# Mixing Fourier modes: a product of 128 columns made as two of 64 on the halves of the array

## The diff under test

A product becomes two. Product j takes the two mode rows 2j and 2j + 1: 64 columns of ft as the stationary operand, 64 columns of wt as the moving one, and it writes partitions 64j to 64j + 63 of the same place in PSUM. The result of a quarter takes 2 * C columns for each x instead of 4 * C, and the copies read accordingly. All blocks that are kept are computed as before; of those that are thrown away, half are no longer computed.

```diff
-        bank = [ps(f"bank{i}", [P, XQ, T * C]) for i in range(2)]
+        bank = [ps(f"bank{i}", [P, XQ, 2 * C]) for i in range(2)]
...
                 for x in range(XQ):
                     kx = n % NQ * XQ + x
-                    last = nc.tensor.matmul(bank[n % 2][:, x, :].rearrange("p (t o) -> p t o", t=T),
-                                            ft[:, kx].rearrange("p t g b -> p (t g b)"), wt[k % 2][:, :, kx * C:(kx + 1) * C],
-                                            start=True, stop=True)
+                    for j in range(2):
+                        rows = slice(2 * j, 2 * j + 2)
+                        last = nc.tensor.matmul(bank[n % 2][64 * j:64 * j + 64, x, :].rearrange("p (t o) -> p t o", t=2),
+                                                ft[:, kx, rows].rearrange("p t g b -> p (t g b)"), wt[k % 2][:, rows, kx * C:(kx + 1) * C],
+                                                start=True, stop=True)
...
-                last = copy(to[k % 2][p, :, quarter(n)], bank[n % 2][p, :, t * C:(t + 1) * C].rearrange("p x o -> p o x"))
+                last = copy(to[k % 2][p, :, quarter(n)], bank[n % 2][p, :, t % 2 * C:(t % 2 + 1) * C].rearrange("p x o -> p o x"))
```

## The program it belongs to

```python
def _L1_conv_ref(x, weight, bias):
    ...
    X = dht2d(x)
    Xr = flip_periodic(X)
    ...
    Xc = X[:, :, sl_h, sl_w]          # 64 x 64 modes
    Xrc = Xr[:, :, sl_h, sl_w]
    kernel = weight                   # [32, 32, 64, 64]
    kernel_rev = flip_periodic(weight)
    x_even = (Xc + Xrc) * 0.5
    x_odd = (Xc - Xrc) * 0.5
    total = jnp.einsum('bixy,ioxy->boxy', x_even, kernel) + jnp.einsum('bixy,ioxy->boxy', x_odd, kernel_rev)
    ...
x = x + _L0_conv_ref(_gn(x), ...)
x = x + _L1_conv_ref(_gn(x), ...)
```

## Where the time went without the edit

| what | value |
|---|---|
| median of 3 runs | 4566.07 us (4565.12 to 4571.3) |
| the profiled execution's own time | 4565.17 us |
| its span in the trace | 4563.3 us |
| mean granted TensorE clock of the span | 0.984 |
| TensorE busy over the span | 4290.7 us (94%) |
| first and last start of a mixing matmul | 3725.8 and 3862.6 us |
| mixing matmuls: records, median of one | 1024, 275 ns |
| TensorE idle before them, until the weights landed | 23.3 us, 10 times |
| DMA share from 3726 to 3743 us | 0.33 |

### One profiled run, no edit

The page is one execution under the profiler, slowest core; times in us unless marked ns, Lnnn a source line. Parts: engine busy times, 40 slices in busy tenths (PEclk is TensorE's granted clock), DMA queues, the critical chain, the costliest instruction groups (busy, mean ns, idle before and its releaser), DMA issues. The chain is left out here.

```text
span 4563.3 us, 121171 instructions
## 1 busy us (share of the span) xinstructions
PE 4290.7 (94%) x40114; PEld 2692.3 (59%) x40114; DVE 2746.9 (60%) x4426; ACT 3289.3 (72%) x6225; POOL 1805.4 (40%) x2099
## 2 busy tenths in 40 slices
PE   4999999999999999999999999999578877999999
PEld 2555555555555555555555555555477777888887
DVE  4555555565555655555555555655589965665555
ACT  3888888888888888888888888888588876333333
POOL 4465564655556465564655556465200000000000
PEclk9999999999999999999999999999799988999999
DMA  5877787787787777877787787777899978999999
GB/s 145 195 186 182 192 199 179 187 196 179 182 194 185 193 186 183 194 198 177 186 194 181 182 195 185 193 184 184 285 353 344 345 278 347 396 404 408 407 405 386
DMA packets 676836, 1092.21 MB, mean 239 GB/s; under 512 B 117521, under 2 KB 548401, under 8 KB 616561
## 3 DMA queue, kind: packets, MB, share of 16 engines
q1 hardware_dynamic: 675952, 1090.82, 83.0%
q10 hardware_dynamic: 768, 0.26, 0.0%
HBM read 763.44 MB, written 327.43 MB: 239 GB/s over the span
## 5 line engine op out<-in xcount | busy, mean ns | idle before, releaser
L370 PE MATMUL bank<-ring_B,w_now 128*64 128x512 f16 (+1 forms) x14283 | 3081.2, 376 | 50.3 <-ACT ring_B L312 23.9
L370 PE MATMUL bank<-ring_A,w_now 128*64 128x512 f16 (+1 forms) x14283 | 3081.8, 376 | 0.0
L370 PEld LDWEIGHTS bank<-ring_B,w_now 128*64 128x64 f16 x14283 | 1541.9, 109 | 1477.6 <-issue 45.3
L370 PEld LDWEIGHTS bank<-ring_A,w_now 128*64 128x64 f16 x14283 | 1541.7, 109 | 26.1
L593 DVE SCALAR_TENSOR_TENSOR ring_A<-bank,ring_A 128x512 f16<-128x512 f32 (+1 forms) x1027 | 696.6, 678 | 1125.1 <-ACT ring_A L438 1112.8
L308 ACT COPY ring_B<-ring_A 64x516 f32<-64x516 f32 x1590 | 988.2, 622 | 517.0 <-DVE ring_A L593 434.1
L310 ACT COPY ring_B<-ring_A 64x516 f32<-64x516 f32 x1059 | 658.5, 622 | 12.2
L743 POOL TENSOR_TENSOR ring_A<-xn,ring_A 128x512 f16<-128x512 f32 x515 | 582.7, 1131 | 94.5 <-POOL xn L741 93.9
L438 ACT ACTIVATE ring_A<-bank 128x512 f16<-128x512 f32 (+1 forms) x1027 | 598.3, 583 | 18.8 <-PE bank L370 14.5
L1469 DVE SCALAR_TENSOR_TENSOR i_ot<-i_ob,i_bias_bc,i_xt 128x512 f32<-128x512 f32 x512 | 363.7, 747 | 288.2 <-DMA i_xt<-x 177.3
L1414 PE MATMUL i_ob<-i_back,i_u 128*128 128x256 f32 x2048 | 528.3, 380 | 7.7 <-ACT i_u L1440 4.4
(11 more groups left out here) (160 smaller groups left out, 4459.9 us busy)
## 6 DMA issues: line engine op xcount, KB each, us to landing
f_xt<-x SPq DMA_DIRECT2D x128, 1024.0 KB, 7.1
i_xt<-x SPq DMA_DIRECT2D x128, 1024.0 KB, 16.2
out<-i_ot SPq DMA_DIRECT2D x128, 1024.0 KB, 14.1
st_in_A<-in_x SPq DMA_DIRECT2D x65, 1024.0 KB, 7.4
st_in_B<-in_x SPq DMA_DIRECT2D x65, 1024.0 KB, 7.7
x_in_A<-in_x SPq DMA_DIRECT2D x324, 192.0 KB, 3.9
res_A<-in_x SPq DMA_DIRECT2D x324, 192.0 KB, 5.2
res_B<-in_x SPq DMA_DIRECT2D x324, 192.0 KB, 5.0
```

The lines of the kernel that those rows point to most:

```text
L370: last = nc.tensor.matmul(dst[64 * half:64 * half + 64, 0:nb * IMG], w_now[n][:, w, 64 * dx:64 * dx + 64], r[side][:, kind, s0:s0 + nb, dx ...
```

## Timing with the edit

Change in run time: -0.28%.

| | before | after |
|---|---|---|
| median | 4566.07 us (4561.84 to 4572.14, 11 runs) | 4552.21 us (4544.97 to 4560.46, 11 runs) |
| profiled execution: its time, its span | 4565.17 us, 4563.3 us | 4549.73 us, 4547.9 us |
| mean granted TensorE clock | 0.984 | 0.982 |

The ratio is 0.9972, with a 95% interval of 0.9963 to 0.9981: the kernel is 0.28% faster, some 13 us. The ends of the interval are 8.7 and 16.9 us (4566.07 times 1 less each end).

What follows compares the result with a forecast made beforehand. Transfers were taken to bound the mixing stage, TensorE only its two ends; 0 to 1.6 us more at each end and nothing in the middle summed to +1 us, so 4565 us, range 4551 to 4577.

Steps and rivals of the forecast that it cites:

- The likeliest case: Mixing stage: a product costs the same up to some 10% more; sum +1 us; within 0.2% had chance 0.59.
- the case that the prediction gave about one chance in four: Mixing stage: loads and streams of the halves overlap, halving a product's time; 13 us, 4553 us; chance about one in four.
- the cost of a product: Mixing matmuls: loads stay in line, so four half-size steps equal two whole ones, 253 ns per product, up to 10% more.
- Where the time can be won: Mixing stage: TensorE is on the path only at the two ends; the middle waits for transfers and gives nothing.
- The front: Mixing stage's start, until the third chunk's weights are requested: with overlapping halves ScalarE then limits, transfers start 5 us earlier.
- The back: Mixing stage's end, last chunk's products alone for 16.19 us after their weights landed: 8.1 us less if halves overlap.
- The way to the other side: Mixing stage: fixed parts or lower clock make a product 350 ns, 5 us on each of eight chunks, 4606 us; slower 0.13.

## Afterwards

### Why the prediction was right or wrong

The measured time, 4552.21 us, lies inside the range of 4551 to 4577 us, at its low end. The likeliest case, about 4565 us and no difference (its own sum was 1 us above the kernel before), did not come; what came is the case that the prediction gave about one chance in four and put at 4553 us.

**The step that failed** is the cost of a product. The prediction took it that the weight loads of the two halves stay in line, since both f32 records of one half come before those of the other, so that four steps of half size cost what two whole ones did, and a product the same or up to 10% more. In fact a whole product (both halves) went from 223 to 118 ns at full clock. This is the main cause of the measured gain: two products that stand on different halves of the array and next to each other in the order run at the same time. With the same instructions ordered by halves, so that neighbours mostly share one, a product took 211 ns and the kernel 4561.15 us (ratio 0.9993, 0.9983 to 1.0002); with the alternating order, but both products on one half, it took 233 ns. The length of loads that the prediction read (113 ns for 32 columns, 201 ns for 128) was the duration of single records, which doesn't tell whether two of them can run at once: after the change a load record lasts 138 ns in the median, and four of them fit in 118 ns. How the overlap is divided between loads and matmuls was not measured apart.

The trace of the kernel before held rows on this that the prediction did not use. The convolutions alternate f16 products of 64 columns between the halves, and two matmuls with 512 moving columns start together every 0.21 to 0.22 us:

```profile
2000.68 0.38 PE L370 MATMUL bank<-ring_B,w_now 128*64 128x512 f16 x1
2000.69 0.38 PE L370 MATMUL bank<-ring_A,w_now 128*64 128x512 f16 x1
2000.90 0.38 PE L370 MATMUL bank<-ring_B,w_now 128*64 128x512 f16 x1
2000.90 0.38 PE L370 MATMUL bank<-ring_A,w_now 128*64 128x512 f16 x1
```

That is some 4.7 columns per ns. The forward transform's f16 matmuls on the whole array, 65 columns every 31 ns or so, reach 2.1 at the same clock of 1.00. So neighbours on different halves already ran at once in f16. What only the runs could show is that they also do in f32, with two records in a row on each half.

On this the Trainium skill has a rule: the page "TensorEngine Tiling (Array Packing)", section "Key Properties", says that different tiles can run LdWeights and Matmul in parallel. The 118 ns of the alternating order, against 211 and 233 ns, agree with it.

**Where the time can be won** was right: at the two ends of the stage alone, since the middle waits for transfers. With the change in the first and last of eight chunks alone the kernel took 4550.80 us (ratio 0.9966, 0.9952 to 0.9980); in the six between them alone, 4565.74 us (0.9999, 0.9987 to 1.0010). In the middle the DMA engines are full at 426 GB/s before and after. In the profiles of all six kernels (before, after and the four experiments) the time from the request of the third chunk's weights to the landing of the last chunk's was 102.9 to 104.8 us, whatever TensorE did.

**The front** was put at 5 us by following ScalarE's multiplications and copies, which then hold TensorE back. It gave 4.8 us (19.89 to 15.07 us from ScalarE's first multiplication to that request), with TensorE waiting 1.3 us for ScalarE's copy ahead of a quarter. So ScalarE's work, and not the products, sets most of what is left of the front.

**The back** was put at 8.1 us, half of the 16.19 us that the last chunk's matmuls took; it gave 6.9 us (21.90 to 14.98 us, from the landing of the last weights to the first load of the next stage). The chunk's matmuls fell from 16.19 to 9.27 us and not to 8.1 us. The term was mis-sized because it halved the slow beginning too. Before, the first quarter took 5.50 us and each of the others 3.57 or 3.58 us; after, the quarters took 2.94, 2.61, 1.87 and 1.89 us. So the beginning cost 1.9 us over the pace of the rest before, and 1.8 us after: it did not shrink, and only the rest went with the products. The granted clock was 0.69 over the first 5.5 us in both. The prediction's 253 ns per product (16.19 us / 64) held this beginning; the pace at full clock was 223 ns.

**Sum.** Front 4.8 us and back 6.9 us, less 1.2 us in the middle (104.63 against 103.47 us), are 10.6 us of the stage. The prediction's 13 us for this case and the 13.9 us between the medians both lie within the 8.7 to 16.9 us of the timed runs. Front and back come from one profile of each kernel and are known to some 1.5 us: with the six middle chunks alone changed, so that the end chunks were still whole products, they took 18.37 and 20.26 us, where the kernel before took 19.89 and 21.90 us.

**The way to the other side** was a product of 350 ns, by fixed costs or by a lower clock for half-used columns. The fixed parts did not come: even with both products on one half a product cost 233 ns at a granted clock of 1.00. The clock did fall in the middle, from 1.00 to 0.65 in the stretch from 3794 to 3811 us, but TensorE was busy for only 10.70 of its 17 us, against 14.79 us before, and the transfers still set the pace. With products of the same 64 columns, but both on one half, the clock stayed at 0.90 to 1.00 in the five stretches of 17 us from 3743 to 3828 us.

### What to carry to other kernels

A product of which only diagonal blocks are kept can be cut into products on separate column halves; give neighbours in the instruction order to different halves, since here the same products ordered half by half gained almost nothing. Before counting on a faster engine, cut the stage by what ends last in each part: here eight chunks became twice as fast on TensorE, and the two at the ends held all of the gain that the runs can show. A record's duration is no cost per instruction where records overlap; take the pace from the start of one consumer to the start of the next.

### What the runs showed of the hardware that wasn't expected

- The two halves overlap although each f32 product shows as two load and two matmul records in a row on its half: 118 ns for both, against 211 ns in the order by halves.
- Two products of 64 columns on one half, alternating with each other, took 233 ns, and ordered by halves 211 ns, both at a clock of 1.00. On one half a record starts every 58 ns in both; the order by halves is cheaper only by the records next to a change of half, of which three on each side overlap.
- Where transfers set the pace, the faster TensorE was busy for less of the time and was granted a lower clock. In the window from 3794 to 3811 us the level was 1.00 with 14.79 us busy, and 0.65 with 10.70 us busy, which is between 0.50 (1.2 GHz) and 1.00 (2.4 GHz). This did not cost the back anything: the last chunk began at 0.69 over 5.5 us both before and after, and with the first and last chunk alone changed, where the clock in the middle was 0.90 to 1.00, the last chunk's matmuls took the same 9.27 us.
